# Attention of the first local stack in groups of 32 queries by 64 keys

**Profiler page.** How to read it: one execution, slowest core, us unless ns; L and a number is a source line. 1 busy time by engine, 2 the same in 40 slices (tenths; PEclk the granted TensorE clock), 3 DMA queues, 4 the chain that set the end, 5 groups by cost and what they waited for, 6 DMA issues and landing times. The chain is left out here.

```text
span 5109.6 us, 65305 instructions; the slowest of 8 cores (5078.7 to 5109.6 us)
## 1 busy us (share of the span) xinstructions
PE 4106.9 (80%) x18252; PEld 2412.7 (47%) x18252; DVE 3263.5 (64%) x5896; ACT 2763.3 (54%) x8068; POOL 2598.7 (51%) x2625
## 2 busy tenths in 40 slices
PE   5587777859997669665998898797997979688777
PEld 2122223322332246332675676575775757555455
DVE  5888862467886664465774675784766758366643
ACT  4555552146664236412775676685776858412555
POOL 0699950007772137223773764683755738232633
PEclk8688897975557679777999899898998989877777
DMA  1000000000000000220000000000000000000000
GB/s 38 0 1 1 0 21 1 9 3 1 0 0 5 0 19 1 92 58 31 1 2 27 1 1 23 6 2 27 1 16 13 2 27 2 16 20 1 23 19 3
DMA packets 32935, 65.34 MB, mean 13 GB/s; under 512 B 7591, under 2 KB 24175, under 8 KB 30402
## 3 DMA queue, kind: packets, MB, share of 16 engines
q1 hardware_dynamic: 31618, 58.02, 3.4%
q0 software_dynamic: 960, 3.15, 0.2%
HBM read 50.15 MB, written 11.01 MB: 12 GB/s over the span
## 5 line engine op out<-in xcount | busy, mean ns | idle before, releaser
L2255 ACT ACTIVATE L_ffn_l_sm<-L_ffn_l_S,L_ffn_l_nmx 96x128 f32<-96x128 f32 (+7 forms) x1824 | 616.4, 344 | 373.2 <-DVE L_ffn_l_nmx L2335 369.8
L2090 POOL TENSOR_TENSOR L_ffn_l_sm<-L_ffn_l_sm,L_ffn_l_rec 96x512 f32<-96x512 f32 (+9 forms) x456 | 431.1, 945 | 487.8 <-DVE L_ffn_l_rec L2342 485.1
L462 PE MATMUL L_attn_Y<-L_attn_hC,ident 128*128 128x512 f32 x768 | 578.6, 857 | 75.2 <-POOL L_attn_hC L552 73.4
L2076 POOL TENSOR_TENSOR L_ffn_l_t<-L_ffn_l_t 128x512 f32<-128x512 f32 x376 | 481.6, 1281 | 177.8 <-DVE L_ffn_l_t L2317 177.8
L2335 DVE TENSOR_REDUCE L_ffn_l_nmx<-L_ffn_l_S 96x4 f32<-96x512 f32 (+9 forms) x456 | 286.2, 628 | 305.8 <-PE L_ffn_l_S L2152 301.9
L2152 PE MATMUL L_ffn_l_S<-L_ffn_kx,L_ffn_l_qT 128*96 128x256 f32 (+7 forms) x1824 | 443.3, 367 | 0.0
L2082 POOL TENSOR_TENSOR L_ffn_l_t<-L_ffn_l_t,L_ffn_l_rn 128x512 f32<-128x512 f32 x376 | 392.1, 1043 | 56.4 <-POOL L_ffn_l_rn L2078 1.8
L486 ACT ACTIVATE L_attn_dA<-L_attn_dt,L_attn_A 128x512 f32<-128x512 f32 x384 | 265.2, 691 | 208.7 <-DVE L_attn_h L630 203.4
L2255 ACT ACTIVATION_READ_ACCUMULATOR L_ffn_l_sm<-L_ffn_l_S,L_ffn_l_nmx 96x1 f32 (+7 forms) x1824 | 354.3, 194 | 0.0
L2112 PE MATMUL L_ffn_l_A<-L_ffn_w_high,L_ffn_h_high 128*128 128x512 f32 x376 | 223.8, 595 | 143.5 <-DVE L_ffn_h_low L2365 91.0
L545 POOL TENSOR_TENSOR L_attn_dBx<-L_attn_dtx,L_attn_BS 128x512 f32<-128x512 f32 x256 | 322.2, 1287 | 0.1
(11 more groups left out here) (387 smaller groups left out, 10147.5 us busy)
## 6 DMA issues: line engine op xcount, KB each, us to landing
w_L_ffn_wqkv<-in_L_ffn_wqkv SPq DMA_DIRECT2D x6, 1536.0 KB, 6.7
L_ffn_tabs_in<-in_L_ffn_tabs SPq DMA_DIRECT2D x8, 512.0 KB, 7.9
w_L_ffn_wo<-in_L_ffn_wo SPq DMA_DIRECT2D x6, 512.0 KB, 7.0
w_L_ffn_w<-in_L_ffn_w SPq DMA_DIRECT2D x8, 384.0 KB, 3.1
x<-in_xT SPq DMA_DIRECT2D x1, 2048.0 KB, 9.3
L_attn_x<-x SPq DMA_DIRECT2D x1, 2048.0 KB
L_attn_back<-L_attn_x SPq DMA_DIRECT2D x1, 2048.0 KB, 10.5
w_L_ffn_w<-in_L_ffn_w SPq DMA_DIRECT2D x2, 1024.0 KB
```

The source lines that it names most:

```text
L462: nc.tensor.matmul(Y[o][:, half(s)], chip.ident[:, :], hC[:, k % HC, :], start=state(s) == 0, stop=state(s) == NS - 1).then_inc(Y_ps, 1)
L2076: nc.gpsimd.tensor_tensor(here, here, t2[:, g % 2, :, :, :], ALU.add).then_inc(sum_in, 1)
L2090: nc.gpsimd.tensor_tensor(here, here, r, ALU.mult).then_inc(norm_in, 1)
L2255: ins = nc.scalar.activation(sm[0:nq, n % RING, h, 0:nk], S[n % 2][0:nq, h, 0:nk], ACT.Exp, bias=nmx[0:nq, n % RING, h:h + 1], accum_out=t ...
```

**Old kernel.**

- median of 3 runs: 5198.52 us
- profiled execution: 5111.45 us, span of its slowest core 5109.6 us
- busy, of that span: PE 4106.9 us (80%), DVE 3263.5 (64%), ACT 2763.3 (54%), POOL 2598.7 (51%)
- mean granted TensorE clock, cores 0 to 7: 0.818 to 0.828
- first local stack: about 2404 to 4430 us of the span
- its first attention block: about 2404 to 2742 us, then the MLP block
- exponentials with their sums, both local stacks (ScalarE, L2255): 616.4 + 354.3 us busy
- normalising the weights (GpSimd, L2090): 431.1 us busy
- DMA over the span: 65.34 MB, 13 GB/s

**Reference program.**

```python
def local_attention(q, k, v):              # blocks of w = 32 queries, keys of this block and the one before
    ...
    mask = (it < jb) | (it > jb + w) | (jb == -1)
    sim = jnp.einsum('bhwie,bhwje->bhwij', bq, bk2) * QK_SCALE
    sim = jnp.where(mask, -jnp.finfo(sim.dtype).max, sim)
    attn = jax.nn.softmax(sim, -1)
    out = jnp.einsum('bhwij,bhwje->bhwie', attn, bv2)

def attn_layer(x, Wqkv, qs, ksc, Wo):
    q, k, v = split(x @ Wqkv)              # each 16 heads x 64
    q = l2norm(q) * qs;  k = l2norm(k) * ksc
    q, k = rotary(q), rotary(k)            # with a scale by position
    return local_attention(q, k, v) @ Wo

for each of 6 layers:
    x = attn_layer(shift_tokens(x), ...) + x
    x = ffn_layer(shift_tokens(x), ...) + x
```

**Change tried.** The attention blocks of the first local stack are rewritten. The last local stack still uses the functions above.

- A unit is 128 queries of one sequence by all 16 heads, made of up to 4 groups of 32 queries, each with its own 64 keys. There are 80 units with 276 groups of 32 in the 6 layers, 328 projection groups and 168 value products.
- Even heads use array rows 0 to 63 and odd heads rows 64 to 127; a group of 32 queries uses its own 32 columns. A unit's scores are 64 products of 32 by 64 (contraction 64) after two mask products of 512 columns, and its mixing with the values is 64 more. `kx` with its zeros is gone.
- Each group's 64 keys of values have to lie at partitions 0 to 63 and, for the other heads, 64 to 127. The values go to DRAM (512 KB per unit) and come back in up to 8 transfers of 128 KB each per unit.
- VectorE subtracts the maximum, ScalarE takes one exponential of up to 1024 columns, VectorE sums it and takes the reciprocal, GpSimd multiplies.
- Outputs come out with queries on partitions, so they are copied by ScalarE, turned by TensorE and copied again. The copies of the turned weights and of all turned q and k move to ScalarE. VectorE's second rotary product is one instruction instead of two.
- Sequences with fewer than 512 used positions start in a unit that may be smaller than 128; the tables are loaded per layer; four memsets of the old layout go.

```diff
-    s = t["qk_s"][:, :].unsqueeze(1).broadcast_to([P, WT, 4 * HD])
+    s = t["qk_s"][:, :].unsqueeze(1).broadcast_to([P, t["tabs"].shape[1], 4 * HD])
...
+G = 32
+PER_UNIT = P // G
...
+    PAIRS, INNER = heads // 2, heads * HD
+    PARTS, GH, HALF_PAIRS = INNER // CH, CH // HD, heads // 4
+    KEYS = G + window
+    q_units, k_units = groups_of(n_q, window)
+    k_first, EXTRA = k_units[0][0], len(k_units) - len(q_units)
+    UPB, KPB = len(q_units), len(k_units)
+    NU, LAG, AHEAD, VRING, GRING = UPB * BATCH, 3, 2, 3, 4
+    unit = lambda n: (n // UPB, *q_units[n % UPB])
...
+        @block.sync
+        def _(sp):
+            loads(sp)
+            saved = 0
+            for n in range(NU):
+                b, start, ng = unit(n)
+                for u in values_at(n):
+                    k0, kg = k_units[u % KPB]
+                    sp.wait_ge(v_in, PARTS * (u + 1))
+                    sp.dma_start(vd[b % 2, k0 - k_first:k0 - k_first + kg * G, :], vn[0:kg * G, u % 2, :]).then_inc(v_saved, 16)
+                    saved += 16
+                    sp.wait_ge(v_saved, saved)
+                need(sp, av_ps, n - VRING + 1)
+                for g in range(ng):
+                    at = start - window + g * G - k_first
+                    for r in range(2):
+                        sp.dma_start(vs[r * KEYS:(r + 1) * KEYS, n % VRING, g, :, :],
+                                     vd[b % 2, at:at + KEYS, r * PAIRS * HD:(r + 1) * PAIRS * HD]).then_inc(v_spread, 16)
+                sp.wait_ge(v_spread, spread_after[n + 1])
...
+            def turn_group(g):
+                pe.wait_ge(final_in, g + 1)
+                free_T(("g", g))
+                flat = t1[:, g % GRING, :, :, :].rearrange("p h a c -> p (h a c)")
+                for i in range(CH // P):
+                    mm = nc.tensor.transpose(T[place_T["g", g] % 2][:, i * P:(i + 1) * P], flat[:, i * P:(i + 1) * P], chip.ident[:, :])
+                mm.then_inc(turn_ps, 1)
+
+            def scores(n):
+                b, start, ng = unit(n)
+                j = first_mask if n % UPB == 0 else n % UPB + 3 - UPB
+                pe.wait_ge(turned, last_group[n])
+                need(pe, less_in, 2 * n)
+                m = mask[:, j, :].unsqueeze(1).broadcast_to([P, PAIRS, KEYS])
+                for r in range(2):
+                    nc.tensor.matmul(by_head(S[r], n), t["ident16"][:, 0:rows(n)], m, start=True, stop=False)
+                for h in range(PAIRS):
+                    for g in range(ng):
+                        k0 = start + g * G - window - k_first
+                        for r in range(2):
+                            mm = nc.tensor.matmul(S[r][g * G:(g + 1) * G, h * KEYS:(h + 1) * KEYS],
+                                                  qT[r * HD:(r + 1) * HD, n % QRING, h, g * G:(g + 1) * G],
+                                                  kT[r * HD:(r + 1) * HD, b % 2, h, k0:k0 + KEYS], start=False, stop=h == PAIRS - 1)
+                mm.then_inc(s_ps, 1)
+
+            def turn_weights(n):
+                pe.wait_ge(norm_in, n + 1)
+                for i in range(2):
+                    free_T(("p", n, i))
+                    out = by_pair(T[place_T["p", n, i] % 2], rows(n))
+                    for h in range(HALF_PAIRS):
+                        seen_by = p[0:rows(n), n % 2, i * HALF_PAIRS + h, :, :].rearrange("p r k -> p (r k)")
+                        mm = nc.tensor.transpose(out[:, h, :], seen_by, chip.ident[0:rows(n), 0:rows(n)])
+                    mm.then_inc(pt_ps, 1)
+
+            def mix(n):
+                pe.wait_ge(pt_in, 2 * (n + 1))
+                pe.wait_ge(v_spread, spread_after[n + 1])
+                need(pe, o_in, 2 * n)
+                for h in range(PAIRS):
+                    for g in range(unit(n)[2]):
+                        for r in range(2):
+                            mm = nc.tensor.matmul(O[r][g * G:(g + 1) * G, h * HD:(h + 1) * HD],
+                                                  pT[r * KEYS:(r + 1) * KEYS, n % 2, h, g * G:(g + 1) * G],
+                                                  vs[r * KEYS:(r + 1) * KEYS, n % VRING, g, h, :], start=True, stop=True)
+                mm.then_inc(av_ps, 1)
+
+            def turn_outputs(n):
+                pe.wait_ge(o_in, 2 * (n + 1))
+                for i in range(2):
+                    free_T(("o", n, i))
+                    out = by_pair(T[place_T["o", n, i] % 2], rows(n))
+                    for h in range(HALF_PAIRS):
+                        made = o[0:rows(n), i * HALF_PAIRS + h, :, :].rearrange("p r d -> p (r d)")
+                        mm = nc.tensor.transpose(out[:, h, :], made, chip.ident[0:rows(n), 0:rows(n)])
+                    mm.then_inc(ot_ps, 1)
+
+            def project_out(n):
+                pe.wait_ge(ot_in, 2 * (n + 1))
+                free_A(("o", n))
+                for h in range(PAIRS):
+                    mm = nc.tensor.matmul(A[place_A["o", n] % 2][:, 0:rows(n)], wo[:, h, :], oT[:, h, 0:rows(n)],
+                                          start=h == 0, stop=h == PAIRS - 1)
+                mm.then_inc(wo_ps, 1)
+            for n in range(-AHEAD, NU + 1):
+                if 0 <= n < NU:
+                    scores(n)
+                if n >= 1:
+                    turn_weights(n - 1)
+                for k, g in enumerate(groups_at(n + AHEAD)):
+                    project(g)
+                    if g >= LAG:
+                        turn_group(g - LAG)
+                    if k == 1 and n >= 1:
+                        mix(n - 1)
+                if n + AHEAD == NU - 1:
+                    for g in range(len(groups) - LAG, len(groups)):
+                        turn_group(g)
+                if n >= 1:
+                    if n + AHEAD >= NU:
+                        mix(n - 1)
+                    turn_outputs(n - 1)
+                for u in values_at(n + 1):
+                    for part in range(PARTS):
+                        values(u, part)
+                if n >= 1:
+                    project_out(n - 1)
...
+            def keep_values(u, part):
+                act.wait_ge(v_ps, PARTS * u + part + 1)
+                need(act, v_saved, 16 * (u - 1))
+                nc.scalar.activation(vn[:, u % 2, part * CH:(part + 1) * CH], A[place_A["v", u, part] % 2][:, :], ACT.Copy).then_inc(v_in, 1)
+
+            def exponents(n):
+                here = p[0:rows(n), n % 2, :, :, :]
+                act.wait_ge(less_in, 2 * (n + 1))
+                nc.scalar.activation(here, here, ACT.Exp).then_inc(exp_in, 1)
+
+            def keep_weights(n, i):
+                act.wait_ge(pt_ps, 2 * n + i + 1)
+                need(act, av_ps, n - 1)
+                nc.scalar.activation(pT[:, n % 2, i * HALF_PAIRS:(i + 1) * HALF_PAIRS, 0:rows(n)],
+                                     by_pair(T[place_T["p", n, i] % 2], rows(n)), ACT.Copy).then_inc(pt_in, 1)
+
+            def outputs(n):
+                act.wait_ge(av_ps, n + 1)
+                need(act, ot_ps, 2 * n)
+                for r in range(2):
+                    nc.scalar.activation(o[0:rows(n), :, r, :], by_head(O[r], n), ACT.Copy).then_inc(o_in, 1)
+
+            def keep_outputs(n, i):
+                act.wait_ge(ot_ps, 2 * n + i + 1)
+                need(act, wo_ps, n)
+                nc.scalar.activation(oT[:, i * HALF_PAIRS:(i + 1) * HALF_PAIRS, 0:rows(n)],
+                                     by_pair(T[place_T["o", n, i] % 2], rows(n)), ACT.Copy).then_inc(ot_in, 1)
...
+            def share(n):
+                here = p[0:rows(n), n % 2, :, :, :]
+                by = rec[0:rows(n), n % 2, :, :].unsqueeze(3).broadcast_to([rows(n), PAIRS, 2, KEYS])
+                pool.wait_ge(rec_in, n + 1)
+                nc.gpsimd.tensor_tensor(here, here, by, ALU.mult).then_inc(norm_in, 1)
...
+            def less_maximum(n):
+                dve.wait_ge(s_ps, n + 1)
+                for r in range(2):
+                    nc.vector.tensor_reduce(nmx[0:rows(n), n % 2, r, :], by_head(S[r], n), AX.X, ALU.max, negate=True).then_inc(max_in, 1)
+                need(dve, pt_ps, 2 * (n - 1))
+                for r in range(2):
+                    dve.wait_ge(max_in, 2 * n + r + 1)
+                    by = nmx[0:rows(n), n % 2, r, :].unsqueeze(2).broadcast_to([rows(n), PAIRS, KEYS])
+                    nc.vector.tensor_tensor(p[0:rows(n), n % 2, :, r, :], by_head(S[r], n), by, ALU.add).then_inc(less_in, 1)
+
+            def total(n):
+                dve.wait_ge(exp_in, n + 1)
+                need(dve, norm_in, n - 1)
+                nc.vector.tensor_reduce(tot[0:rows(n), n % 2, :, :], p[0:rows(n), n % 2, :, :, :], AX.X, ALU.add).then_inc(tot_in, 1)
+                dve.wait_ge(tot_in, n + 1)
+                nc.vector.reciprocal(rec[0:rows(n), n % 2, :, :], tot[0:rows(n), n % 2, :, :]).then_inc(rec_in, 1)
+
+            def add_out(n):
+                b, start, _ = unit(n)
+                here = chip.xw[:, b, start:start + rows(n)]
```

(117 more changed lines are left out.)

222 lines of the change are left out of this document (added).

**Effect.** New time over old: 0.9747, so faster.

The changed kernel takes 5016.68 us (median of 10 runs, 4965.61 to 5137.3), against 5197.49 us for the kernel before on the same chips. The ratio is 0.9747, 95% interval 0.9704 to 0.979: faster by 2.5%. In some executions of either kernel one die is granted a lower clock and the run is longer, so every ratio here, and every difference between two kernels, is taken from the executions without that, whose median is called the compared median: 5110 us before and 4981 us after. The kernel before was run both times, and its compared median is 5110 us beside the changed kernel and 5092 us beside them, so a difference of up to some 20 us between the changed kernel and an experiment says nothing.

A forecast was written before the change was run, and what follows sets the result against it. The prediction took TensorE to bound the changed stage: about 60 us less there, against 80 us more for serial hand-overs, net plus 20 us. It forecast 5220 us, with 5010 to 5470 to hold it 8 times in 10.

The forecast's parts named there:

- TensorE bounds the stage that changes: First local stack: TensorE sets the stage's time, busy 193 of 200 us in a stretch of the first attention block.
- the price follows the weights' width: Small score and mix products: 32 columns of weights cost an estimated 33 ns, under the old mix's 46; 583 us.
- products might not overlap across row halves: Strongest way to slower: small products cost 46 ns or do not overlap, taking 813 us; time about 5450 us.
- The fast end that the prediction named: Small products on TensorE at 20 ns an instruction would bring the kernel near 4990 us.
- An estimated 80 us more: Longer attention steps hand over more often in series (weights and outputs copied, turned, projected), adding 80 us.
- net of plus 20 us: Whole kernel: TensorE's about 60 us less against 80 us more for serial hand-overs.
- the old masks, scores and mix: TensorE before the change: 0.26, 0.95 and 0.37 us per four-head step; 400 steps are 632 us.
- the projections and output projections together: TensorE: fewer output projections give back 37 us, fewer projection groups and value products about 32.
- the last three steps of a layer: Where the added serial hand-overs were expected above all, within the estimated 80 us more.
- The large relief on ScalarE ... lie[s] off the path: One long exponential per unit replaces four with sums per step; claimed not to shorten the TensorE-bound stage.
- the round trip: Values go to DRAM and back in the attention blocks; claimed to have a step of about 20 us to hide in.

**Why the prediction was wrong: the price of a small product, and what was done with the time it left.**

The prediction was 5220 us, no change within 2%; the kernel became 2.5% faster, 5016.68 us. The time lies just inside the stated range, at its fast end, and that is luck: the price of the small products was 350 us too dear, and some 200 us of the saving that this left was lost in other terms.

**The main cause of the measured outcome** is that the scores and the mix, cut into 32 by 64 products, run side by side in different columns and rows of TensorE's array. In the stage that changed, the busy time of the two went from 386.8 + 209.9 = 597 us to 122.3 + 120.1 = 242 us, although their instructions went from 4,800 to 17,664. With only the order of the loops changed, so that eight products in a row used the same rows and columns, the same instructions cost 46 ns for 11 to 14, 913 us in the stage, and the kernel took 5616.29 us, 9.5% more than the kernel before. So without the overlap, cutting the products small is a loss.

**"TensorE bounds the stage that changes"** was right for the kernel before, where it was busy 193 of 200 us in the stretch that the prediction read. Putting one exponential over all four heads in place of four there, which left ScalarE 264 us less to do, gained nothing: 5100 us against 5092 in comparable executions.

**The step that failed** is the price of a small product: "the price follows the weights' width", an estimated 33 ns, with 583 us for the 17,664 instructions. Measured were 242 us of busy time, 14 ns on average. The prediction scaled the 46 ns of one step of the old mix by width alone. What neighbours do entered only as a risk, that products might not overlap across row halves; that they overlap across columns did not enter. Width did not lower the price: with all neighbours at one place, products with 32 columns of weights and 64 moving columns cost the same 46 ns as the old mix with 64 and 47. For this shape, the number of different places that neighbours use in turn goes with the price: one place 46 to 53 ns, two row halves 32, two column places 27, two columns by two row halves 16, four columns 14, four columns by two row halves 11 to 14. These are prices for this shape only: the old mix itself alternated between two column halves, and still cost 46 ns. The fast end that the prediction named, 20 ns and 4990 us, was still too dear for the product and too fast for the time, for the reason in the next step. The Trainium skill, in "TensorEngine Tiling (Array Packing)", section "Tiling Modes", says that different tiles can run weight loads and products in parallel; the runs agree, with 14 ns against 46. The Trainium skill, in "TensorE: Matmul & The Clock Gate", section "Part 3: Packing small matmuls — row/col tiling", has a weight load overlap running products only when the row group differs. Different row halves do bring an overlap here, 32 ns against 53 with a single column place. But with all neighbours on the same 64 rows and only the columns changing, the price is 14 ns and the kernel took 5012.02 us: here the measurement differs from that rule and decides.

**"An estimated 80 us more" for handing over in series** named the right mechanism and mis-sized it. Counted from one instruction's start to the next one's, idle time left out, the small products took 233 us in the stage where the prediction had 583. That alone would turn its net of plus 20 us into 330 us less, and measured in comparable executions were 129 us less, 4981 us for 5110. The traces of the stage divide the missing 200 us, to within 10. TensorE's idle time in the stage rose by 166 us and not 80. Its other work gave back less than forecast, by some 125 us, chiefly in two places: the old masks, scores and mix took 556 us and not the 632 that one step of the first layer gave when multiplied by 400, and the projections and output projections together gave back about 8 us and not 69. The clock has a part in this that isn't separated: TensorE runs at 1.2 GHz behind the waits of 1.5 us, and the stretches at that clock grew from 345 to 601 us.

Nor does the idle time lie mainly in the last three steps of a layer, where the prediction looked for it, but in units throughout: ahead of the turned outputs, which the kernel before does not have, TensorE waits 134 us, in 127 waits over 80 units. VectorE, which works 11.3 of some 17.2 us, stood idle until the output projection and the next scores were done, and TensorE then waited for VectorE, GpSimd and ScalarE. With the next scores put ahead of the turning and projection of the outputs, the kernel took 4794.36 us, 187 us less than the 4981. Filling the wait ahead of the turned outputs with value products instead gained nothing (4994 us against 4981).

**"The large relief on ScalarE ... lie[s] off the path"** was right for the old structure and wrong for the new one. With one exponential per head put back into the changed kernel it took 5222.7 us, 2.4% more than the kernel before. The cheap products and the long exponential each needed the other: the long one alone gained nothing in the old kernel.

**That the round trip** of the values **through DRAM hides** held as far as the profile shows: DMA went from 11 to 69 GB/s in the stage, and no wait of a compute engine on it is among the 60 longest. It was not tried without the transfers.

Open are how the 187 us divide over the layers, how much of the smaller saving is the clock's, and why the scores at 14 ns stay dearer than the mix at 11.

**What to carry to other kernels.**

Before pricing small products, look at which rows and columns of the array each neighbour uses, and price the sequence, not the product: the loop order alone was worth 594 us here. When the bounding engine becomes much faster, do the sum again for the next limit, which here was no engine's total but two engines taking turns; look for one idle wait in every step on each of them, and move the work that feeds the other engine ahead of the work that doesn't. Look at the granted clock behind such waits too: here waits of about 1.5 us, in unit after unit, were followed by stretches at half the clock.

**What the runs showed of the hardware that was not expected.**

- Float32 products of 64 by 32 weights and 64 columns: 46 to 53 ns an instruction at one place in the array, 32 ns over two row halves, 27 ns over two column places, 16 ns over two by two, 14 ns over four column places, 11 ns in the mix with the row halves alternating too.
- An idle stretch of 1.6 us in a stage where TensorE is otherwise busy was followed by about 3 us at a granted clock of 0.50, with the projections of 512 columns at 0.43 us from start to start for 0.23. The stage has 79 stretches at 0.50, the kernel before 34.
